# A recurrent scan: layer input gathered in a bank of its own in two column tiles, projected rows summed by TensorE, and an output stage in pairs of groups

### What does this kernel compute?

```python
def step(carry, tok):
    slots, St = carry
    q = tok @ sb_wq + sb_bq
    a = softmax(einsum('bd,bnd->bn', q, slots) / scale)
    read = einsum('bn,bnd->bd', a, slots)
    slot_out = read @ sb_wo + sb_bo
    g = sigmoid(a)[..., None]
    slots = (1 - g) * slots + g * (a[..., None] * wr[:, None, :])
    xh = tok @ p_win + p_bin
    ba = softmax((xh @ b_wq + b_bq) @ b_keys.T / scale)
    bindings = einsum('bn,bnd->bd', ba, slots)
    xh = xh + bindings @ bp_w + bp_b
    for l in range(2):
        qkv = xh @ dn_wqkv[l] + dn_bqkv[l]
        ...
        xh = _ln(xh + o @ dn_wo[l] + dn_bo[l], dn_lng[l], dn_lnb[l])
    slots = (1 - g2) * slots + g2 * (ba[..., None] * xh[:, None, :] @ sup_w + sup_b)
    return (slots, St), slot_out + xh @ op_w + op_b
y = scan(step)
return _ln(y, oln_g, oln_b) @ ow + ob
```

### Which lines change?

Six things are done in the scan: XT_ moves to bank 6 and becomes 128 partitions, two halves that are both summed later by a doubled w_q0 and from_x; the 16 base_p products alternate between the halves; each live row is multiplied by TensorE with its factor, which DVE spreads over columns (kap_b); the wait for u_ready is left out; the layer input and the bias rows are put into PSUM ahead of w2K; qkv's bias is added by DVE. The output stage gets two of each buffer and bank, and its order is interleaved over two groups.

```diff
-        XT_, XO_, U_ = bank[0][0:H, 0:B], bank[0][0:H, 32:32 + B], bank[0]
+        XT_, XO_, U_ = bank[6][:, 0:B], bank[0][0:H, 32:32 + B], bank[0]
...
-                def rows_of_xo(t, tau):
+                def rows_of_xo(c, t, tau):
                     j = tau % J
                     pe.wait_ge(S["xs_ready"], t + 1)
                     pe.matmul(XO_, xs[0:B, :], core.ident[0:B, 0:B], start=True, stop=True).then_inc(S["xoT_in_psum"], 1)
+                    if tau == 0:
+                        pe.wait_ge(S["base_p_ready"], c * 2 + 3)
+                    for h in range(2):
+                        pe.matmul(XT_[H * h:H * h + H, :], in_rep[tau % 4][:, Z.XH:Z.XH + H], eighth[:, :], start=True, stop=False)
+                    for b in range(J):
+                        pe.matmul(bank[2][B * b:B * b + B, 0:QB + 2 * H], first[:, :], from_b[:, b, :], start=True, stop=False)
                     pe.wait_ge(S["w2K_ready"], t + 1)
...
-                        rows_of_xo(t, tau)
-                        pe.wait_ge(S["u_ready"], t + 1)
-                        pe.matmul(XT_, in_rep[tau % 4][:, Z.XH:Z.XH + H], quarter[:, :], start=True, stop=False)
-                        if tau == 0:
-                            pe.wait_ge(S["base_p_ready"], c * 2 + 3)
+                        rows_of_xo(c, t, tau)
                         pe.wait_ge(S["w2K_T_ready"], t + 1)
                         for p in range(B // 2):
-                            pe.matmul(XT_[:, 2 * p:2 * p + 2], base_p[:, p, :], w2K_T[:, 2 * p:2 * p + 2], start=False, stop=False)
-                        pe.wait_ge(S["w3_ready"], t + 1)
-                        pe.matmul(XT_, w3[:, :], same_b[:, 0:B], start=False, stop=True).then_inc(S["xhT_in_psum"], 1)
+                            half = slice(H * (p % 2), H * (p % 2) + H)
+                            pe.matmul(XT_[half, 2 * p:2 * p + 2], base_p[:, p, :], w2K_T[:, 2 * p:2 * p + 2], start=False, stop=False)
+                        pe.wait_ge(S["kap_ready"], t + 1)
+                        pe.wait_ge(S["row_p_ready"], t + 1)
+                        for i in range(live(tau)):
+                            half = slice(H * (i % 2), H * (i % 2) + H)
+                            row = row_p[:, i, :] if i else in_rep[tau % 4][:, Z.WRP:Z.WRP + H]
+                            mm = pe.matmul(XT_[half, :], row, kap_b[:, i, :], start=False, stop=i >= live(tau) - 2)
+                        mm.then_inc(S["xhT_in_psum"], 1)
                         pe.wait_ge(S["xhT_ready"], t + 1)
                         for j in range(J):
-                            mm = pe.matmul(bank[1][B * j:B * j + B, 0:QB], xhT[:, :], w_qkv[:, 0, j, :], start=True, stop=True)
+                            mm = pe.matmul(bank[1][B * j:B * j + B, 0:QB], xhT[:, :], w_q0[:, j, :], start=True, stop=True)
                         mm.then_inc(S["qkv_in_psum"], 1)
                         for j in range(J):
-                            pe.matmul(bank[2][B * j:B * j + B, 0:QB + 2 * H], xhT[:, :], from_x[:, j, :], start=True, stop=False)
+                            pe.matmul(bank[2][B * j:B * j + B, 0:QB + 2 * H], xhT[:, :], from_x[:, j, :], start=False, stop=False)
...
-                        step(dve.tensor_tensor_reduce(junk[:, :], gabn[:, :], col(tau, Z.BA), -0.25, 0.0, ALU.mult, ALU.add, cwr[:, :]))
-                        dve.wait_ge(S["row_p_ready"], t + 1)
-                        step(mul(prod_c[:, 1:last, :], row_p[:, 1:last, :], kap[:, 1:last].unsqueeze(2).to_broadcast([P, use, H])))
-                        step(total(part3[:, :], prod_c[:, 1:last, :].rearrange("p i d -> p d i")))
-                        stt(out=w3[:, :], in0=col(tau, Z.WRP), scalar=cwr[:, :], in1=part3[:, :], op0=ALU.mult, op1=ALU.add).then_inc(S["w3_ready"], 1)
+                        step(dve.tensor_tensor_reduce(junk[:, :], gabn[:, :], col(tau, Z.BA), -0.25, 0.0, ALU.mult, ALU.add, kap[:, 0:1]))
+                        mul(kap_b[:, 0:last, :], same_b[:, 0:B].unsqueeze(1).to_broadcast([P, last, B]), kap[:, 0:last].unsqueeze(2).to_broadcast([P, last, B])).then_inc(S["kap_ready"], 1)
...
-                                dve.tensor_copy(qkv[:, :], E_).then_inc(S["qkv_ready"], 1)
+                                add(qkv[:, :], E_, b_q0[:, :]).then_inc(S["qkv_ready"], 1)
...
+        R_, Y_, YT_, O_ = core.bank[0:2], core.bank[2:4], core.bank[4:6], core.bank[6:8]
...
+                reads_of(0)
+                outputs_of(0)
+                for g in range(NG):
+                    if g < NG - 1:
+                        reads_of(g + 1)
+                        outputs_of(g + 1)
+                    project(g)
```

More of the change, by code:

```diff
@@ L1211, in scan_tokens @@
     LOADS = 11 + Z.L * (9 * J)
-    PER = 802
+    PER = 770
     QB = 3 * DH + 1
@@ L1230, in scan_tokens @@
         centre = sb("centre", [H, H])
-        turn_x, turn_o = sb("turn_x", [H, H + 1]), sb("turn_o", [H, P])
+        turn_x, turn_o, turn_b, twice = sb("turn_x", [H, 2 * H]), sb("turn_o", [H, P]), sb("turn_b", [H, P]), sb("twice", [H, 2 * H])
         right = sb("right", [H, J * QB + 2 * H])
-        from_x, from_o, from_o2 = sb("from_x", [H + 1, J, QB + 2 * H]), sb("from_o", [P, J, QB + 2 * H]), sb("from_o2", [P, H])
+        w_q0, b_q0, last_row, first = sb("w_q0", [P, J, QB]), sb("b_q0", [P, QB]), sb("last_row", [H + 1, B]), sb("first", [P, B])
+        from_b, from_x, from_o, from_o2 = sb("from_b", [P, J, QB + 2 * H]), sb("from_x", [P, J, QB + 2 * H]), sb("from_o", [P, J, QB + 2 * H]), sb("from_o2", [P, H])
         g1_col, b1_col, bo1_col, b2_col = (sb(n, [H, 1]) for n in ("g1_col", "b1_col", "bo1_col", "b2_col"))
@@ L1236, in scan_tokens @@
         c_qkv, c_x, c_sum, b1_row, g2_row = sb("c_qkv", [P, QB]), sb("c_x", [P, H]), sb("c_sum", [P, 1]), sb("b1_row", [P, H]), sb("g2_row", [P, H])
-        quarter = sb("quarter", [P, B])
+        eighth = sb("eighth", [P, B])
         sup_xo = sb("sup_xo", [H + 1, 2 * H])
@@ L1262, in scan_tokens @@
         prod_c, prod_a, prod_e, prod_y = (sb(n, [P, k, N]) for n, k in (("prod_c", NC), ("prod_a", NC), ("prod_e", NC), ("prod_y", CH // J)))
-        kap, part3, w3 = sb("kap", [P, NC]), sb("part3", [P, H]), sb("w3", [P, H])
+        kap, kap_b = sb("kap", [P, NC]), sb("kap_b", [P, NC, B])
         s1, logits, nmax, den, rden = sb("s1", [P, 1]), sb("logits", [P, N]), sb("nmax", [P, 1]), sb("den", [P, 1]), sb("rden", [P, 1])
-        e_a, a, aK, E, omg, w2, w2K, baK, gabn, keep, cwr = (sb(n, [P, k]) for n, k in (
-            ("e_a", N), ("a", N), ("aK", N), ("E", N), ("omg", N), ("w2", N), ("w2K", N), ("baK", N), ("gabn", N), ("keep", N), ("cwr", 1)))
+        e_a, a, aK, E, omg, w2, w2K, baK, gabn, keep = (sb(n, [P, k]) for n, k in (
+            ("e_a", N), ("a", N), ("aK", N), ("E", N), ("omg", N), ("w2", N), ("w2K", N), ("baK", N), ("gabn", N), ("keep", N)))
         mult = sb("mult", [P, NC])
@@ L1271, in scan_tokens @@
         early2, junk3 = sb("early2", [P, N]), sb("junk3", [P, H])
-        xhT, xoT = sb("xhT", [H + 1, B]), sb("xoT", [H + 1, B])
+        xhT, xoT = sb("xhT", [P, B]), sb("xoT", [H + 1, B])
         qkv = sb("qkv", [P, 3 * DH + 1])
@@ L1400, in _ @@
                 step(pool.memset(keep_all[:, :, :], 1.0))
-                for ap in (xhT[:, :], xoT[:, :], b1_cols[:, :], rstd2[:, :], small[:, 0:1]):
+                step(pool.memset(turn_b[:, :], 0.0))
+                step(pool.memset(last_row[:, :], 0.0))
+                step(pool.memset(last_row[H:H + 1, :], 1.0))
+                step(pool.memset(first[:, :], 0.0))
+                step(pool.memset(first[0:1, :], 1.0))
+                for ap in (xoT[:, :], b1_cols[:, :], rstd2[:, :], small[:, 0:1]):
                     step(pool.memset(ap, 1.0))
@@ L1419, in _ @@
                 for j in range(J):
+                    pe.matmul(bank[7][B * j:B * j + B, 64:64 + QB], last_row[:, :], w_qkv[:, 0, j, :], start=True, stop=True)
                     mm = pe.matmul(bank[7][B * j:B * j + B, 0:QB], b1_cols[:, :], w_qkv[:, 1, j, :], start=True, stop=True)
@@ L1425, in _ @@
                 pe.wait_ge(S["turn_ready"], 2)
-                pe.matmul(bank[7][0:H + 1, 0:J * QB + 2 * H], turn_x[:, :], right[:, :], start=True, stop=True).then_inc(S["mixed_x"], 1)
+                pe.matmul(bank[7][:, 0:J * QB + 2 * H], turn_x[:, :], right[:, :], start=True, stop=True).then_inc(S["mixed_x"], 1)
+                pe.matmul(bank[4][:, 0:J * QB + 2 * H], turn_b[:, :], right[:, :], start=True, stop=True).then_inc(S["mixed_b"], 1)
+                pe.matmul(bank[5][:, 0:J * QB], twice[:, :], w_qkv[0:H, 0, :, :].rearrange("h j e -> h (j e)"), start=True, stop=True).then_inc(S["doubled"], 1)
                 pe.matmul(bank[6][:, 0:J * QB + 2 * H], turn_o[:, :], right[:, :], start=True, stop=True).then_inc(S["mixed_o"], 1)
-                pe.wait_ge(S["from_ready"], 4)
+                pe.wait_ge(S["from_ready"], 7)
                 pe.wait_ge(S["sup_bp_ready"], 2)
@@ L1542, in _ @@
```

(169 more changed lines are left out.)

4 lines of the change are left out of this document (2 added, 2 removed).

### What does the profiler show before the change?

One profiled execution on the slowest core, in us unless ns is written; L12 is line 12 of the kernel. 1 busy time (PEld: TensorE's weight loads), 2 busy tenths in 40 slices (PEclk: granted clock), 3 DMA queues, 4 the chain that ended last, 5 costly groups with the idle time before them and its releaser, 6 DMA issues. The chain is left out here.

```text
span 6188.4 us, 88847 instructions
## 1 busy us (share of the span) xinstructions
PE 3472.8 (56%) x24498; PEld 2586.1 (42%) x24499; DVE 3468.9 (56%) x12848; ACT 1421.9 (23%) x5876; POOL 538.3 (9%) x625
## 2 busy tenths in 40 slices
PE   6771009993335656555565655656555658415870
PEld 4541006772224444444444444444444436314650
DVE  3336314554537868687786877868687244450111
ACT  2211003331212222222222222222222144201220
POOL 0000660004610000000000000000000000012012
PEclk8885559996655555555555555555555577658995
DMA  5002122223210010101001010010101100003431
GB/s 172 21 0 78 46 72 78 77 77 103 93 45 14 17 26 14 29 14 27 16 16 28 16 27 16 15 28 14 29 14 27 55 3 0 1 18 100 133 111 31
DMA packets 357807, 263.33 MB, mean 43 GB/s; under 512 B 92452, under 2 KB 310741, under 8 KB 355349
## 3 DMA queue, kind: packets, MB, share of 16 engines
q1 hardware_dynamic: 341031, 225.31, 12.9%
q0 software_dynamic: 16384, 33.59, 1.8%
HBM read 161.64 MB, written 97.62 MB: 42 GB/s over the span
## 5 line engine op out<-in xcount | busy, mean ns | idle before, releaser
L1435 PE MATMUL banks<-scan_prod_e,scan_same_b 128*128 128x64 f32 x1728 | 402.1, 425 | 215.1 <-DVE scan_prod_e L1642 215.1
L1435 PEld LDWEIGHTS banks<-scan_prod_e,scan_same_b 128*128 128x128 f32 x1728 | 378.1, 330 | 290.5 <-DVE scan_prod_e L1642 290.5
L1499 PE MATMUL banks<-scan_w2K_T,scan_base_p 128*64 128x2 f32 x4096 | 454.8, 246 | 0.0
L1499 PEld LDWEIGHTS banks<-scan_w2K_T,scan_base_p 128*64 128x64 f32 x4096 | 452.4, 227 | 0.0
L1986 POOL MEMSET mha_head<- 128x8 f32 x1 | 0.1, 104 | 3249.4 <-POOLq L80 3249.4
L1490 PE MATMUL banks<-ident,scan_aK 32*64 32x16 f32 x512 | 50.7, 272 | 411.7 <-DVE scan_aK L1642 411.7
L1454 PE MATMUL banks<-ident,scan_no 32*16 32x32 f32 x2048 | 77.6, 230 | 307.3 <-DVE scan_no L1768 307.3
L1490 PEld LDWEIGHTS banks<-ident,scan_aK 32*64 32x64 f32 x512 | 37.2, 199 | 441.9 <-DVE scan_aK L1642 421.1
L2458 DVE COPY experts_y<-banks 128x256 f32<-128x256 f32 x64 | 27.2, 425 | 325.5 <-PE banks L2416 325.5
L842 PE MATMUL banks<-w_up,experts_xT 128*128 x576 | 208.8, 444 | 0.3 <-DVE experts_xT L881 0.3
L642 POOL DMA_INDIRECT dispatched<-dispatch_stage,dispatch_put x192 | 197.3, 1028 | 57.4 <-issue 57.4
(11 more groups left out here) (612 smaller groups left out, 9184.2 us busy)
## 6 DMA issues: line engine op xcount, KB each, us to landing
scan_in_rep<-record SPq DMA_DIRECT2D x524, 64.2 KB, 1.9
experts_w<-in_L_ffn_w_dram SPq DMA_DIRECT2D x128, 256.0 KB, 2.9
experts_x<-dispatched SPq DMA_DIRECT2D x288, 64.0 KB, 1.8
results<-experts_y SPq DMA_DIRECT2D x288, 64.0 KB, 1.6
dispatched<-attn_zeros SPq DMA_DIRECT2D x1, 16384.0 KB, 60.0
record<-scan_in_rec SPq DMA_DIRECT2D x8, 1028.0 KB, 4.1
dispatched<-attn_zeros SPq DMA_DIRECT2D x1, 8192.0 KB, 88.1
scan_keep_all<-keep SPq DMA_DIRECT2D x8, 1024.0 KB, 5.1
```

The lines of the kernel that those rows point to most:

```text
L1435: mm = pe.matmul(A_, same_b[:, :], prod_e[:, i, :], start=i == 0, stop=i == last - 1)
L1499: pe.matmul(XT_[:, 2 * p:2 * p + 2], base_p[:, p, :], w2K_T[:, 2 * p:2 * p + 2], start=False, stop=False)
```

### How long did it take before?

| what | value |
|---|---|
| median of three runs | 6190.57 us (6185.23 to 6361.78) |
| the profiled execution | 6190.1 us, span 6188.4 us, mean granted TensorE clock 0.625 |
| busy: PE, PEld, DVE, ACT | 3472.8, 2586.1, 3468.9, 1421.9 us |
| 3300 to 3600 us (inside the scan): PE, DVE, ACT busy of 300 us | 177.0, 232.8, 75.6 us; granted clock 0.51 |
| idle of DVE ahead of the copy of qkv, 2200 to 4800 us | 177.0 us in 91 of 112 steps |
| one group of the output stage, waits of DVE for PE: reads, outputs, projection | 5.79, 5.95, 3.96 us |

### Faster or slower?

The kernel now needs 3.4% less time.

The changed kernel takes 5978.51 us in the median (5970.15 to 5981.85), the kernel before 6187.9 us in the runs beside it; the ratio is 0.9664, with a 95% interval from 0.9645 to 0.9683: faster by 3.4%. The profiled execution has a span of 5976.1 us and a mean granted TensorE clock of 0.631. A few executions of these kernels take some 3% longer at a lower granted clock (6362.4 us at 0.602 for the kernel before, 6208.42 us at 0.605 for the changed kernel with the old output stage), and the ratios are taken without them.

A forecast was written before the change was run, and what follows sets the result against it. TensorE was taken to bound the scan step and, with two groups in flight, the output stage. 6190 less 190 (scan) and 60 (output stage) gave 5940 us, between 5830 and 6080; faster by over 2% had chance 0.85.

The forecast's parts named there:

- TensorE bounds a scan step, VectorE only ties with it at ten live rows: Scan step: VectorE idles 2.87 us until the projection of the result arrives; with ten live rows that idle time is gone.
- The halves overlap, so 3.55 us become about 1.8: Scan's 32 slot-product instructions: alternating between two column halves lets them overlap, halving 3.55 us to about 1.8 a step.
- the strongest doubt: Scan: halves do not overlap for 128-row loads moving two columns; step 0.7 us longer, 6220 us; within 2% had chance 0.11.
- Each live row costs a product of 0.11 us on TensorE, 0.74 us a step in place of 0.40 for the sum's one product: Scan, projected rows: two instructions per live row, about 0.11 us; 6.75 rows in the mean give 0.74 us, replacing w3's 0.40.
- That costs less than VectorE's lost work gains at many rows: Scan at ten live rows: VectorE loses two long passes and the w3 operation, gains one short spreading; no separate size given.
- The slot products start 0.4 us earlier: Scan step: the wait for the U copy (0.69 us idle) goes, bias and layer-input products push back; net some 0.4 us.
- this push-back: Scan, TensorE's order: bias and layer-input products ahead of w2K's turning delay it; counted only within the net 0.4 us.
- A step gains 1.8 us at best; 1.5 is taken, the scan 190: Scan: 1.8 + 0.4 - 0.35, about 1.8 us a step at best; 1.5 taken, times 128 steps: 190 us.
- 0.3 us taken off for latencies as a lump: Scan step: gain lowered from about 1.8 us at best to 1.5, as latencies remain.
- A group of the output stage takes about 16 us, the stage gains 60: Output stage: two groups in flight, TensorE's 15.7 us bounds a group at about 16 instead of 24.5; 60 us over eight.
- the base of the sum: Whole kernel: the 6190 us from which the forecast subtracted the gains of scan and output stage.

### Why was the prediction right, and what it mis-sized?

The main cause of the 209 us is that TensorE's products into the layer input were split over two halves of the array's columns and overlap. In each step of the scan, the 32 instructions of the slot products (base_p with w2K) took 3.55 us before and 1.88 after, with the same rows, columns and granted clock (0.51 over the scan in both, so nearly all at the lower of its two levels, 1.2 GHz). With all products into the layer input sent to one half, and nothing else altered, they took 3.58 us again and the kernel 6275.8 us: 297 us more than the changed kernel, and 1.5% more than the kernel before.

Point by point:

- *TensorE bounds a scan step, VectorE only ties with it at ten live rows.* Right. VectorE waited for qkv in 104 of 128 steps before (202.3 us in all) and in every step after (210.3 us). The 24 steps without a wait are those of ten rows, and there the copy of qkv began only 0.03 us later behind the copy of xh than elsewhere.
- *The halves overlap, so 3.55 us become about 1.8.* Right: 1.88. The ground for it was a pair of rows of the kernel before: four loads in two halves took 0.29 us, two in the same columns 0.33. Those loads filled 32 rows; the strongest doubt, that loads of all 128 rows with two moving columns would not overlap, did not come true. What a failing overlap would cost had been put too low: with one half a step grows by 1.07 us over the kernel before in the mean, and 0.7 had been forecast, as the terms of the row products and of the earlier start (below) were both too favourable.
- *Each live row costs a product of 0.11 us on TensorE, 0.74 us a step in place of 0.40 for the sum's one product.* This term was mis-sized. The price of a row held: from the first row product to the copy of xh it takes 0.67 us at four rows and 1.31 at ten, 0.107 for each row. But the mean is 0.98 us, and 0.44 before, so 0.55 more a step and not 0.34. The 0.40 is a duration, with the 0.29 us of its last instruction in it; the 0.74 has the spacing of the rows alone, without the 0.34 us from the last product's start to the copy.
- *That costs less than VectorE's lost work gains at many rows.* Right in kind. With VectorE summing the rows again the kernel took 6027.15 us, 49 more. The move gains from six rows on, 0.3 us a step at six, 0.8 at eight, 1.3 at ten, while at four rows it costs 0.2. Part of these gains is VectorE's longer wait for the new row in that run, 97.1 us in all where it was 21.9 before the change.
- *The slot products start 0.4 us earlier.* Mis-sized too. They start 0.27 us earlier at four rows (4.35 us behind the logits' maximum before, 4.08 after) and 0.24 in the mean of all steps. The wait for the copy of U, the row that the step writes, did go; but the eight instructions that put the bias rows into PSUM, 0.82 us, stand between w2K's being ready and its turning (its transposition by TensorE). The prediction named this push-back; its net of 0.4 was too large. With the bias rows behind the qkv products the kernel took 5882.56 us, 96 less: this one placement gives back more than half as much as the scan won.
- *A step gains 1.8 us at best; 1.5 is taken, the scan 190.* It gained 1.33 and the scan 169: 1.68 by the overlap and 0.24 by the earlier start, less 0.55 for the rows and 0.04 elsewhere in the step. That 1.5 came nearer than the sum of its own terms is owed to 0.3 us taken off for latencies as a lump, and not to the terms.
- *A group of the output stage takes about 16 us, the stage gains 60.* The mechanism was right, and the size was off: at the lower granted clock a group takes 17.63 us, and the stage gains 51. The 15.7 us counted as TensorE's are the sum of VectorE's three waits for it in a group (5.79, 5.95 and 3.96), not its own time. TensorE itself is busy for 16.2 us of a group, before and after, and it waits twice in each: 0.78 us until VectorE has completed the reads, and 0.67 until ScalarE has copied the turned outputs. With the old output stage alone put back the kernel took 6024.5 us, 46 more.

The sum of the two gains, 169 and 51, less 1 ahead of the stage and 7 behind it, is the 212 us between the two profiled executions. The forecast of 5940 us was 38 us short, 21 of them in the scan, 9 in the output stage and the rest around the stage and in the base of the sum. Part of the 9 may be chance: the same stage took 124.9 to 134.1 us from run to run, with the granted clock of its later groups.

The Trainium skill's page TensorEngine Tiling (Array Packing), section Tiling Modes, says that different tiles can load weights and multiply in parallel. The trace agrees, with 1.88 us against 3.58 for the same 32 instructions.

### What carries over to other kernels?

Where a chain of small accumulating products waits on a path, and each uses at most half of the columns, send them by turns to two halves and let the next product sum both: here that halved 3.55 us a step for the price of a doubled weight. Work moved "into idle time" ahead of a wait must be held against the moment at which that wait ends: 0.82 us of products ahead of a wait that was over almost as they began cost 96 us over 128 steps, and a later gap took them at next to no cost. A sum moved from VectorE to TensorE paid here only in the steps of many rows; measure by size of step, not over the whole. And a term that replaces another must be measured between the same two events: here a duration was held against a spacing.

### What did the runs show of the hardware?

Two halves of columns over the same 128 rows overlap almost fully for weights of 64 columns in 4-byte floats: 32 loads and products took 1.88 us in two halves and 3.58 in one, and from the first of them to the first row product it took 1.73 and 3.44 us, 0.054 and 0.107 for each. The two passes of one product are given one after the other for the same half, and the overlap is still almost twofold: the row products start in pairs, one in each half 0.007 us apart, and a pair comes every 0.107 us (granted clock 0.51). In this kernel a half of the array's columns is also a half of PSUM's partitions, and no run separates the two.

The Trainium skill's page TensorE: Matmul & The Clock Gate, in Part 3 on packing small matmuls, says that weight loads overlap with products in flight only where the row group differs. Here the rows were the same and only the columns differed, and the loads overlapped: 1.79 us for 32 loads against 3.49 in one half. The measurement decides.

How many columns move made no difference to the spacing at this size: the slot products move two columns and the row products 32, and both come at some 0.054 us in two halves (32 in 1.73 us, and 16 in 0.85). With 128 moving columns the overlap is seen as well. The two products that form the new row write to different columns in three steps of four, where their four instructions took 0.64 us; in every fourth step both write to the same columns, and they took 1.06 us. The slot products behind them then started 0.42 us later, 4.50 us behind the logits' maximum in place of 4.08.
